# Chunked weight loading at the start, a reordered first window, and the first expert's weight split moved into the stage before

### Which function is being tuned?

```python
x = x + attn(cond(x, W, A, Bm, scalings, itok_B_0_6), Wq, Wk, Wv, Wo)       # x: 64 x 64 x 512
x = x + ffn(cond2(x, itok_B_1_198, weights), gate_w, fc1, fc2, proj, shared_*)
# cond:  H = x W^T + scaled low-rank adapter chosen per sequence (A: "XA", then B)
# attn:  16 heads of 32, RoPE on Q and K, causal softmax, Wo
# cond2: each sequence's 64x64 matrix, chosen by index
# ffn:   8 experts (top 2 of a router) + one shared expert with a sigmoid gate
```

### Which lines change?

W and Wk are loaded and split as four chunks each, every load with a semaphore of its own. In block 0 the groups `XA`, `HG` and `KG` wait for each chunk instead of for the whole. The opening runs `VG + 2` ahead of the first scores, and no longer turns the first probabilities; a new function `entry` takes the place of the first window and puts XA and the first H group of block 1 between the first softmax and its use. The order of weight splits among the evictions changes with it. The first expert's split (`first_w`) moves from the start of the third stage into the last block of the second, into buffers that the two stages now share; the wait for the last output stores moves from the end of the second stage to GpSimd, ahead of its first scatter.

```diff
+        WLOADS += chunks_of("W", second_stage)
+        WLOADS += [("B", a["B_T"], B_hi[:], B_lo[:], v_flat[:, 0:D])]
+        WLOADS += chunks_of("Wk", v_flat[:, KD * D:2 * KD * D])
+        WLOADS += [whole("Wq", first_stage), whole("Wv", second_stage), whole("Wo", first_stage)]
...
-            for u in range(UNITS):
-                window((0, 1), (0, 0), (1, 0), u, (0, 0, u - 1) if u else None)
+            (entry or window)((0, 1), (0, 0), (1, 0), 0, None)
+            for u in range(1, UNITS):
+                window((0, 1), (0, 0), (1, 0), u, (0, 0, u - 1))
...
@@ TensorE, mm @@
+                    if is_opening(ii, p) and k in (XA, HG, KG):
+                        for c in chunks:
+                            if k == XA:
+                                pe.wait_ge(s_xlo, c + 1)
+                            else:
+                                need(f"{'W' if k == HG else 'Wk'}{c}", ii, p)
+                            last = three(out, [pairs[c]], more=lora or c < KD - 1, before=c > 0)
+                    else:
+                        last = three(out, pairs, more=lora or not tail, before=not head)
...
@@ TensorE @@
                 def opening(dense, ahead):
-                    for k in range(VG + 2):
+                    for k in range(VG + 3):
                         mm(*dense, k)
                     scores(*dense, 0)
-                    mm(*dense, VG + 2)
                     mm(*dense, VG + 3)
-                    PTp(*dense, 0, 0)
-                    PTp(*dense, 0, 1)
+
+                def entry(dense, attn, ahead, u, prev):
+                    mm(*dense, XA)
+                    mm(*dense, HG)
+                    PTp(*attn, 0, 0)
+                    PTp(*attn, 0, 1)
+                    mm(*dense, HG + 1)
+                    PV(*attn, 0)
+                    scores(*attn, 1)
+                    mm(*dense, HG + 2)
+                    wo(*attn, 0)
+                    mm(*dense, HG + 3, range(0, KD // 2))
+                    mix(*attn, 0)
+                    PTp(*attn, 1, 0)
+                    PTp(*attn, 1, 1)
+                    mm(*dense, HG + 3, range(KD // 2, KD))
...
@@ VectorE @@
                 def opening(dense, ahead):
+                    split_w("W0")
+                    adapters()
+                    split_w("W1")
                     post(*dense, XA)
+                    split_w("W2")
                     xalo(*dense)
...
+                    for c in range(KD):
+                        xsplit(*ahead, c)
                     soft(*dense, 0, 0)
                     soft(*dense, 0, 1)
-                    norm(*dense, 0, 0)
-                    norm(*dense, 0, 1)
-                    xsplit(*ahead, 2)
-                    xsplit(*ahead, 3)
+
+                def entry(dense, attn, ahead, u, prev):
+                    post(*dense, XA)
+                    norm(*attn, 0, 0)
+                    xalo(*dense)
+                    norm(*attn, 0, 1)
+                    post(*dense, HG)
+                    oT(*attn, 0)
+                    soft(*attn, 1, 0)
+                    post(*dense, HG + 1)
+                    soft(*attn, 1, 1)
+                    wo(*attn, 0)
+                    norm(*attn, 1, 0)
+                    post(*dense, HG + 2)
+                    norm(*attn, 1, 1)
...
@@ stage_shared, queue @@
                 blocks(sp, body)
-                for s in s_ost:
-                    sp.wait_ge(s, 16 * NBLK)
...
@@ stage_shared, ScalarE @@
+                def first_w(ii, p, i):
+                    act.wait_ge(keep["s_first"], 16)
+                    act.wait_ge(s_pj, blk(ii, p, KS, EARLY - 1))
+                    w = slice(*PARTS[i])
+                    act.activation(keep["w_hi"][:, w], keep["big"][:, w], ACT.Copy).then_inc(keep["s_whi"][i], 1)
...
+                        if nxt is None and 0 <= m - EARLY < len(PARTS):
+                            first_w(ii, p, m - EARLY)
...
@@ stage_experts, ScalarE (VectorE alike) @@
-                first_w(0)
                 split_x(0, 0)
-                first_w(1)
                 gate(0, 0)
                 split_x(0, 1)
-                first_w(2)
                 split_w(1, [0])
```

More of the change, by code:

```diff
@@ L52 @@
 EW = PARTS[2][1]
+EARLY = -(-EW // PIECE) + 2
 RING = 3
@@ L120, in stage_attention @@
         s_lora = sem("lora_const_loaded")
-        s_wraw = [sem(f"weight_raw{i}") for i in range(4)]
         s_whi, s_wlo = sem("weight_hi"), sem("weight_lo")
@@ L144, in stage_attention, with chunks_of, whole @@
         s_xfst, s_xfTst = sem("xf_stored"), sem("xfT_stored")
[L146 to L151, removed]
-        v_flat = V[:].rearrange("p u b h d -> p (u b h d)")
[L154 to L163, removed]
+        v_flat = V[:].rearrange("p u b h d -> p (u b h d)")
+        first_stage, second_stage = KT[1].rearrange("p a b -> p (a b)"), QT[1].rearrange("p a b -> p (a b)")
+        def chunks_of(name, stage):
+            src = a[f"{name}_T"].rearrange("(k p) m -> p k m", p=P)
+            return [(f"{name}{c}", src[:, c, :], w_hi[name][:, c, :], w_lo[name][:, c, :], stage[:, c * D:(c + 1) * D])
+                    for c in range(KD)]
+        def whole(name, stage):
+            return (name, a[f"{name}_T"].rearrange("(k p) m -> p k m", p=P), w_hi[name][:], w_lo[name][:],
+                    stage[:, 0:KD * D].rearrange("p (k m) -> p k m", k=KD))
+        WLOADS = [("A", a["A_T"].rearrange("(k p) m -> p k m", p=P), A_hi[:], A_lo[:],
+                   first_stage[:, 0:KD * P].rearrange("p (k m) -> p k m", k=KD))]
+        WLOADS += chunks_of("W", second_stage)
+        WLOADS += [("B", a["B_T"], B_hi[:], B_lo[:], v_flat[:, 0:D])]
+        WLOADS += chunks_of("Wk", v_flat[:, KD * D:2 * KD * D])
+        WLOADS += [whole("Wq", first_stage), whole("Wv", second_stage), whole("Wo", first_stage)]
+        WPLACE = {n: i for i, (n, *_) in enumerate(WLOADS)}
+        STAGED_AFTER = {"Wq": "A", "Wv": f"W{KD - 1}", "Wo": "Wq"}
+        s_wraw = [sem(f"weight_raw_{n}") for n in WPLACE]
         def is_final(jj, q):
@@ L210, in following, with drive @@
             return (*attn, u + 1) if u + 1 < UNITS else (*dense, 0)
-        def drive(eng, opening, window, closing):
+        def drive(eng, opening, window, closing, entry=None):
             last = NBLK // 2 - 1
             opening((0, 0), (0, 1))
-            for u in range(UNITS):
-                window((0, 1), (0, 0), (1, 0), u, (0, 0, u - 1) if u else None)
+            (entry or window)((0, 1), (0, 0), (1, 0), 0, None)
+            for u in range(1, UNITS):
+                window((0, 1), (0, 0), (1, 0), u, (0, 0, u - 1))
             with eng.Fori(1, last) as ii:
@@ L236, in xload @@
                       .then_inc(s_raw[c % 2], 16)
[L238 to L245, removed]
+                for i, (n, src, _, _, stage) in enumerate(WLOADS):
+                    if n in STAGED_AFTER:
+                        sp.wait_ge(s_wlo, WPLACE[STAGED_AFTER[n]] + 1)
+                    sp.dma_start(stage, src).then_inc(s_wraw[i], 16)
                     if n == "A":
@@ L251, in _ @@
                             sp.dma_start(dst if dst is lidx else dst[:], src).then_inc(s_lora, 16)
-                    if n == "Wk":
+                    if n == f"Wk{KD - 1}":
                         for dst, src in ((cos, a["cos"]), (sin, a["sin"]), (causal, a["causal"]), (ident, a["ident"]),
@@ L346, in xsplit, with split_w @@
                     act.activation(x_hi[:, c, :], raw[c % 2][:], ACT.Copy).then_inc(s_xhi, 1)
[L348 to L358, removed]
+                def split_w(n):
+                    _, _, hi, _, stage = WLOADS[WPLACE[n]]
+                    act.wait_ge(s_wraw[WPLACE[n]], 16)
+                    act.activation(hi, stage, ACT.Copy).then_inc(s_whi, 1)
+                split_w("A")
+                for c in range(KD):
+                    act.wait_ge(s_x0[c], 16)
+                    act.activation(x_hi[:, c, :], KT[0][:, c, :], ACT.Copy).then_inc(s_xhi, 1)
                 def evict(ii, p, k):
@@ L414, in opening @@
                 def opening(dense, ahead):
+                    split_w("W0")
+                    split_w("W1")
                     evict(*dense, XA)
[L416 to L419, removed]
+                    split_w("W2")
+                    split_w("W3")
+                    split_w("B")
+                    evict(*dense, HG)
+                    evict(*dense, HG + 1)
+                    for c in range(KD):
+                        split_w(f"Wk{c}")
+                    evict(*dense, HG + 2)
+                    evict(*dense, HG + 3)
+                    split_w("Wq")
+                    evict(*dense, KG)
+                    evict(*dense, KG + 1)
+                    split_w("Wv")
+                    evict(*dense, KG + 2)
+                    evict(*dense, KG + 3)
+                    split_w("Wo")
                     for k in range(QG, VG):
                         evict(*dense, k)
-                    for k in range(VG, VG + 2):
```

(153 more changed lines are left out.)

### What did one profiled run look like?

One profiled execution on the slowest core, in us unless ns is written; L12 is line 12 of the kernel. 1 busy time (PEld: TensorE's weight loads), 2 busy tenths in 40 slices (PEclk: granted clock), 3 DMA queues, 4 the chain that ended last, 5 costly groups with the idle time before them and its releaser, 6 DMA issues. The chain is left out here.

```text
span 1920.2 us, 35090 instructions
## 1 busy us (share of the span) xinstructions
PE 1850.2 (96%) x12124; PEld 1554.9 (81%) x12125; DVE 852.0 (44%) x1458; ACT 586.6 (31%) x1059; POOL 514.9 (27%) x611
## 2 busy tenths in 40 slices
PE   7899999999999879999999999999989999999997
PEld 5778787777877658888888888888879999999996
DVE  5675867758677746422122121212142333332321
ACT  4343434344343433111111111111133333333322
POOL 2350432405224000055500000000014444454442
PEclk9999999999999989999999999999999999999999
DMA  5022222222221433102010110102044555544443
GB/s 176 24 68 64 82 67 64 63 69 76 66 70 52 136 108 124 66 1 67 1 68 2 65 43 23 66 1 113 1 159 94 120 123 123 123 82 81 77 78 45
DMA packets 75474, 140.44 MB, mean 73 GB/s; under 512 B 16770, under 2 KB 25858, under 8 KB 75234
## 3 DMA queue, kind: packets, MB, share of 16 engines
q1 hardware_dynamic: 57378, 101.52, 16.1%
q0 software_dynamic: 17984, 37.38, 10.9%
HBM read 86.10 MB, written 52.83 MB: 72 GB/s over the span
## 5 line engine op out<-in xcount | busy, mean ns | idle before, releaser
L1071 PE MATMUL pt<-xb_hi,s_hi 128*128 128x512 f32 x704 | 275.3, 391 | 6.9 <-DVE s_lo L1230 6.9
L1072 PE MATMUL pt<-xb_lo,s_hi 128*128 128x512 f32 x704 | 274.9, 391 | 0.0
L1073 PE MATMUL pt<-xb_hi,s_lo 128*128 128x512 f32 x704 | 274.7, 390 | 0.0
L1246 DVE TENSOR_TENSOR hidden<-hidden,pt 128x512 f32<-128x512 f32 x88 | 60.5, 687 | 451.0 <-ACT hidden L1017 450.9
L1017 ACT ACTIVATE hidden<-pt 128x512 f32<-128x512 f32 x88 | 52.6, 598 | 509.8 <-PE pt L1073 509.8
L1458 PE MATMUL pu<-e_hi,xgT_hi 128*128 (+1 forms) x568 | 190.6, 336 | 3.1 <-DVE xgT_lo L1538 3.1
L1460 PE MATMUL pu<-e_hi,xgT_lo 128*128 (+1 forms) x568 | 183.6, 323 | 0.0
L1459 PE MATMUL pu<-e_lo,xgT_hi 128*128 (+1 forms) x568 | 183.2, 323 | 0.0
L1071 PEld LDWEIGHTS pt<-xb_hi,s_hi 128*128 128x128 f32 x704 | 132.7, 189 | 34.7 <-issue 7.1
L1553 DVE TENSOR_TENSOR e_hT_lo<-pu,e_hT_hi 128x384 fp32r<-128x384 f32 x71 | 39.5, 556 | 261.6 <-ACT e_hT_hi L1435 261.6
L1073 PEld LDWEIGHTS pt<-xb_hi,s_lo 128*128 128x128 f32 x704 | 132.8, 189 | 27.6
(11 more groups left out here) (228 smaller groups left out, 3930.2 us busy)
## 6 DMA issues: line engine op xcount, KB each, us to landing
e_raw<-in_expert_w SPq DMA_DIRECT2D x14, 704.0 KB, 5.1
big<-in_shared_w SPq DMA_DIRECT2D x11, 768.0 KB, 4.2
x<-in_x SPq DMA_DIRECT2D x32, 256.0 KB, 3.8
x_rows<-x SPq DMA_DIRECT2D x32, 256.0 KB, 2.0
xf_rows<-xf SPq DMA_DIRECT2D x64, 128.0 KB, 2.5
xf_T<-xfT SPq DMA_DIRECT2D x32, 256.0 KB, 3.1
rows<-xf_T SPq DMA_DIRECT2D x32, 256.0 KB, 4.0
x1s<-x_rows SPq DMA_DIRECT2D x32, 256.0 KB, 4.9
```

Source lines behind the costliest of these rows:

```text
L1071: pe.matmul(out, lh, rh, start=first, stop=False)
L1072: pe.matmul(out, lh, rl, start=False, stop=False)
L1073: return pe.matmul(out, ll, rh, start=False, stop=last)
L1246: v.tensor_tensor(hid[j][:], hid[j][:], F2[j][:], ALU.mult).then_inc(s_h, 1)
```

### How long did it take before?

| | before |
|---|---|
| time, median of 3 | 1921.39 us |
| profiled execution, its own time | 1922.03 us |
| its span in the profile | 1920.2 us |
| TensorE busy (PE) | 1850.2 us, 96% |
| VectorE busy (DVE) | 852.0 us, 44% |
| ScalarE busy (ACT) | 586.6 us, 31% |
| GpSimd busy (POOL) | 514.9 us, 27% |
| mean granted TensorE clock | 0.988 of full speed |

### What was predicted before the run?

TensorE carries the kernel almost throughout, so only its standstills or lower-clock stretches can be won back: 4 (start) + 3 (first scores) + 3.4 (third stage) = 10.4 us, giving 1911 us, range 1906 to 1916.

### Did it help?

The kernel needs nearly the same time, 0.38% less.

The changed kernel takes 1913.68 us (median of 7 runs, 1912.08 to 1915.59), the kernel before 1921.49 us on the same chip (1920.27 to 1922.60): a ratio of 0.9962, interval 0.9952 to 0.9972, so 5.4 to 9.2 us less.

The account below looks back on a forecast made before the run.

Parts of the forecast that it names:

- the opening: Start of the first stage through the first scores: worth 7 us, 4 for W in chunks and 3 at the scores.
- The stage change: Second to third stage: 1.8 us from the stores' wait and 1.6 us from the first expert's split, 3.4 us.
- The front of the opening: Kernel start: with W in chunks the first H group ends some 4 to 5 us earlier; counted as 4 us.
- GpSimd's chain of rotations starts from the K groups and moves forward with them: First stage: GpSimd's rotations would come earlier along with the K groups; no separate size given.
- its way to slower: Entry stalls lower TensorE's clock, weight splits between K groups starve GpSimd, gains lost: about 1926 us; slower had chance 0.03.
- I count 3 us: First scores: the V group put ahead fills 2.7 us of TensorE's 4.3 us wait for GpSimd; 3 us counted.
- the 2 us that the prediction allowed for: Second scores: entry puts less work between them and their use, so a wait of about 2 us can appear.

### Why was the prediction right, and where it was not?

The time (1911 us forecast, 1913.68 measured, range 1906 to 1916) and the direction held, but the parts did not: the opening gave less than counted, and a term that the prediction left out made up for part of it. That the time fell inside the range was in part luck: without the 2.8 us of that term it would have been about 1916.5 us (an estimate, 1913.68 + 2.8), just outside.

**The main cause of the gain lies in the later stages.** With the later stages' change alone the kernel took 1913.75 us beside 1920.67 (4.8 to 10.6 us less by the interval); with the first stage's change alone 1917.77 us (1.0 to 4.4 us less). The prediction had it the other way round, 3.4 and 7 us.

**The stage change: right.** The prediction counted 1.8 us for the stores' landing behind the barrier and 1.6 us for the first expert's split. The two waits went from 3.39 and 3.06 us to 1.59 and 1.48 us. From the last `hidden` of the shared expert (its last hidden tile) to the first expert matmul, the four kernels with the old stage change need 12.8 to 12.9 us and the four with the new one 9.5 us: 3.4 us. Up to the first `e_h` (the first tile's hidden rows) it is 19.1 to 20.3 us and 16.8 to 17.0 us, 3.1 us by the means; the 19.1 us is the trace of before alone, where the low clock ended sooner.

**A missing term: where buffers lie.** The prediction held that the change can only win back stretches in which TensorE stands still or runs at a lower clock, and so put the third stage's steady part at nothing. The shared buffers moved the operands to other addresses, and the projection matmuls follow each other at 227 in place of 232 ns, at full granted clock. First to last tile takes 471.5 to 472.4 us in the three kernels with the old placement (one of them with the transposed hidden rows moved) and 468.8 to 469.4 us in the five with the new one: 2.8 us by the means. With the new placement alone, and the splits and the stores' wait as before, it was 469.4 us, and the kernel took 1918.07 us beside 1920.67 (0.8 to 4.2 us less). Moving the transposed hidden rows to the front of the stage's buffers changed nothing (471.5 us). The placement as a whole is shown as the cause; which buffers, and the mechanism, are open.

**The front of the opening: right.** The prediction counted 4 us for W in chunks. The first H group's eviction comes at 23.8 us on average with the old opening and at 20.0 us with the new one (four traces each): 3.8 us.

**"GpSimd's chain of rotations starts from the K groups and moves forward with them": half wrong.** This is the first failed step. In the profiled pair the chain starts 3.5 us sooner (35.65 and 39.10 us) but ends only 1.5 us sooner (64.67 and 66.20 us). The change moved the splits of Wv and Wo to later groups, into the time when GpSimd rotates. Each of them takes VectorE 3.4 us there, and a GpSimd operation beside it takes 3.2 to 3.4 us in place of 1.3 to 1.8. Two such pairs stand where one stood, and the chain takes 29.0 in place of 27.1 us. With the splits put back to their groups it took 27.2 us, and the kernel 1908.83 us beside 1920.67. The Trainium skill says in "GPSIMD Engine Reference", section "Key points", that GpSimd shares its SBUF interfaces with VectorE and contends with instructions that have two SBUF inputs. The trace agrees: the split has two inputs in SBUF, and the stretched operations are 3.2 to 3.4 us long. The prediction had named splits that starve GpSimd as its way to slower, but put no price on it in the sum.

**"I count 3 us" at the first scores: wrong.** This is the second. The wait for GpSimd did shrink, from 4.3 to 2.5 us. But ScalarE now evicts the last V group only behind both exponentials, and the first H group of block 1 needs that bank: TensorE stood for 3.2 us, which the prediction did not have. The second softmax, ahead of its transposes, cost another 1.9 us, about the 2 us that the prediction allowed for. The waits between 20 and 135 us grew from 7.4 to 9.5 us in place of shrinking. A lower granted clock followed the standing still in both kernels (0.50 between 65 and 70 us before, 0.73 between 75 and 80 us after). With that eviction alone moved between the exponentials, the wait was 1.0 us, the clock stayed at 1.00, the first `xfT` came 3.1 us earlier, and the kernel took 1910.24 us beside 1919.76.

So the opening won 3.8 us at its front and gave a good part of it back. At the first `xfT` eviction, about 100 us in and just behind the reordered window, the two kernels with the new opening as it is (100.0 and 102.6 us) lead the four with the old one (101.5 to 102.9 us, mean 102.1) by 0.8 us; two traces that lie 2.6 us apart make this a rough figure, and by the times the first stage's change alone is worth 1.0 to 4.4 us. The parts by traces are 0.8, 3.4 and 2.8 us, 7.0 us in all, inside the measured 5.4 to 9.2 us.

**What does not belong to the change.** In the profiled pair the lead grows from 1.5 us at the first `xfT` to 2.9 us at the last one (682.6 and 679.7 us). The kernel whose first stage is untouched gains on the same trace of before too: it is 1.4 us behind at the first (102.9 and 101.5 us) and 1.1 us ahead at the last (681.5 us). The trace of before has a granted clock of 0.76 and 0.90 in the two windows from 640 to 660 us, that of after 0.83 and 1.00, and that of the kernel with the untouched first stage 1.00 in both. This is one execution's clock; it helps to make the profiled pair differ by 9.1 us where the medians differ by 7.8.

### What carries over to other kernels?

Price a moved operation by what runs beside it at its new place: a two-input VectorE split that cost GpSimd nothing ahead of its chain of rotations cost 2 us inside it. When work is put ahead of a softmax, follow the banks: an eviction that frees the next group's bank should not stand behind the softmax on its engine (here that cost 3.2 us). And compare a steady loop's time per round before and after even where its instructions are the same: placement alone moved it by 0.6%, and a right total can hide two wrong parts.

### What did the runs show of the hardware that was not expected?

Matmuls with equal shapes, operand types and granted clock followed each other at 232 or 227 ns, depending on where the third stage's buffers lay. The same two values came back in every kernel with the same placement, 232 ns in three and 227 to 228 ns in five.

The low clock behind equal waits lasts for different lengths from one execution to the next: behind the old change from the second stage to the third, the first 36 expert matmuls took 8.1 us in one trace and 9.2 us in three others. Two single traces can differ by a microsecond or two for no reason of the kernel.

A GpSimd operation beside a two-input VectorE split ended 1.2 us behind the split and took 3.2 to 3.4 us, and the split 3.4 us. Elsewhere such operations take 1.3 to 1.8 us and the split 2.3 us. It looks as if each waited for the other in turn; no run isolates that.
